# Four layers, two samples per core: second-layer products by pairs, mask work on GpSimd, a split first transfer and a new order

### Which function is being tuned?

```python
# layer 0: grouped attention, 32 heads of 8, then + x and a layer norm
scores = q @ k.T / sqrt(8) + mask;  x = layer_norm(softmax(scores) @ v @ Wo + bo + x) * gamma + beta
# layer 1: channels attend to channels (256 x 256, 16 heads of 8 over the 128 tokens)
m = mask.astype(x.dtype)                       # (b, 1, 256)
xm = x * m;  n = sum(m);  mean = sum(xm) / n;  var = sum(xm * xm) / n - mean * mean
xn = (xm - mean) / sqrt(relu(var) + 1e-5) * m  # the masked instance norm
# softmax(q k / sqrt(8)) gives the mean of v and of v * v, so a mean and a standard deviation
x = std * xn + mean_of_v
# layer 2: attention, 16 heads of 16, gated by tanh(gate), added to x
# layer 3: token shift, five mixes with tanh, a scan over the 128 tokens
#          (a + w * s), a norm by groups of 8, a gate, then a second norm and the last feed-forward:
x = x + sigmoid(xr @ Wr.T) * (square(relu(xk @ Wk.T)) @ Wv.T)   # the sigmoid is made of a tanh
```

### What does the change do?

Layer 1's products are issued by pairs of units (8 matmuls, 8 blocks a lane, each after 2 exponentials) where it was fours. The first transfer goes in two halves, with a semaphore each, and the first product waits for the second half only ahead of its second part; lane 1's turned input is requested ahead of lane 0's masks. The mask columns and the masked input `XM1` are computed by GpSimd and not by DVE. The table load for the last tanh is no longer issued by lane 1 right after the logarithm and exponential of the second norm; it comes with the first tanh that needs it. All four order strings are new; TensorE's holds 32 dummies (52 before), of them one ahead of the first product of lane 0 where six were.

```diff
@@ -62,10 +62,10 @@
 MIX_TILES = (3, 2)
 
 ORDER = {
-    "pe": "0wwwww1w0010010010ww1000101001wwwww0010w0001010001001w01w000111001110w10w011w01w0w1101w00w111w01001101ww00w1001wwww010010101000010w0101010www11wwwww101ww11111011111001111101w110001w0ww10w0110100001101011101www101000001000101010011011110010110100010101110110111011w010w0111",
-    "act": "00101000010010010010101000011010110011011111101110000000000000001011111101101111111011010101110000001111010101010000100010111100111101011010110011",
-    "pool": "01011010000001011101110",
-    "dve": "0000001100010001000010010010101100111101111100111000000011001000001100111110101001011111111111110000000011110110101000101111100100000101011010010110100010011100001110101010111011101100100100110101011101001101111",
+    "pe": "1w00010011000ww100100100ww1www0010w0001010000w10w110w01110001011010w0110101w10100w111010w10w101w00w100100100010100010100010w000101001101111101111111111w1111101111000w10ww10w01101000w101w01011101wwww101000001000010110101110001110100000111011110110111011w0100111",
+    "act": "00101000011000010010011000101100110011011110111110000000000000000011111011111101111111010101110000001111010101001000010001101111110011011010101011",
+    "pool": "100100111001000001101011110",
+    "dve": "0001000011001000000000101111010011011111100110000001010010000110011111010001101111111111110000000011110110101000101111100100000101011010010110100000111000011001101011011111101100100100101101011110011001111",
 }
 
 
@@ -80,13 +80,13 @@
     "act_l2": "hi2q x2_sb exp_done2:4 o_raw2 ot2_sb",
     "act_l3": "xxt3:2 wd3 vrep3:1 ew3:2 ws3 keys3 vrep3b:1 r3 vrep3c:2 values3 g3_sb vch3 gw3 sq3 log3 grs3 kk3:2 tr3",
     "dve_l0": "lo0:2 qt0_sb kt0_sb c_var max_read0:4 nm0 c_hat m0_sb n_valid kt1_sb o_norm0 var0 x1",
-    "dve_l1": "lo1q qt1_sb xm1 max_read1:8 nm1 m1_sb mean1 o_norm1 var1 x2",
+    "dve_l1": "lo1q qt1_sb max_read1:8 nm1 m1_sb mean1 o_norm1 var1 x2",
     "dve_l2": "lo2q qt2_sb max_read2:2 nm2 m2_sb o_norm2 x3",
     "dve_l3": "sx3 xm3 t53:1 xw3 t53b:2 ruk3 gt3 bon3 pr3_last att3 y3 x4:2 sx4 xkr3:2 kk3b:2 done",
-    "pool_l1": "c_rstd rstd0 xn1",
+    "pool_l1": "c_rstd rstd0 xm1 xn1",
     "pool_l3": "x53:4 pr3:3 xr3",
 }
-ALONE = ("lv3 m0_in xc_in mx_in out_stored opened mask_set mask_odd m_split lo1k lo2k exp_scores0 exp_done0 pv_done0 "
+ALONE = ("mk lv3 m0_in xc_in mx_in out_stored opened mask_set mask_odd m_split lo1k lo2k exp_scores0 exp_done0 pv_done0 "
          "exp_scores1 exp_done1 pv_done1 exp_scores2 pv_done2 xh3 xh3_t xnt3 var3 rstd3 a3 sc3 xr3_last dve pool").split()
 PLACE = {name: 0 for name in ALONE}
 GROUP = {name: name for name in ALONE}
@@ -242,6 +242,7 @@
         lane_sem = [{name: groups[c][g] for name, g in GROUP.items()} for c in range(B)]
         bias_in = ctx.enter_context(nc.semaphore("bias_in"))
         wq0_in = ctx.enter_context(nc.semaphore("wq0_in"))
+        wq0b_in = ctx.enter_context(nc.semaphore("wq0b_in"))
         w0_in = ctx.enter_context(nc.semaphore("w0_in"))
         km_in = ctx.enter_context(nc.semaphore("km_in"))
         w1_in = ctx.enter_context(nc.semaphore("w1_in"))
@@ -315,10 +316,11 @@
                 sp.dma_start(MXR[:, c, :], mask1[c].broadcast_to([P, D])).then_inc(lane_sem[c]["mx_in"], 16)
 
             W_O0, W_L2, W_L3 = W_COLS["o0"][0], W_COLS["kv2"][0], W_COLS["maa1"][0]
-            sp.dma_start(FQ[:, :, :], first_q).then_inc(wq0_in, 16)
+            for n, landed in enumerate((wq0_in, wq0b_in)):
+                sp.dma_start(FQ[:, n, :], first_q[:, n, :]).then_inc(landed, 16)
             sp.dma_start(FKV[:, :, :], first_kv).then_inc(w0_in, 16)
+            sp.dma_start(CXT[:, :, :], turned).then_inc(cxt_in, 16)
             lane_masks(0)
-            sp.dma_start(CXT[:, :, :], turned).then_inc(cxt_in, 16)
             lane_masks(1)
             lane_rest(0)
             sp.dma_start(W1[:, :], w1).then_inc(w1_in, 16)
@@ -408,8 +410,11 @@
                 pe.wait_ge(wq0_in, 16)
                 if c:
                     pe.wait_ge(cxt_in, 16)
-                project(bank(2)[:, 0:D], [CXT[:, NC + n, :] if c else FQ[:, n, 0:P] for n in range(NC)], [FQ[:, n, P:P + D] for n in range(NC)],
-                        bias=row("bq0")).then_inc(sem["proj0"], 1)
+                mm(bank(2)[:, 0:D], CXT[:, NC, :] if c else FQ[:, 0, 0:P], FQ[:, 0, P:P + D], start=True, stop=False)
+                pe.wait_ge(wq0b_in, 16)
+                mm(bank(2)[:, 0:D], CXT[:, NC + 1, :] if c else FQ[:, 1, 0:P], FQ[:, 1, P:P + D], start=False, stop=False)
+                pe.wait_ge(bias_in, 16)
+                mm(bank(2)[:, 0:D], ONES[:, :], row("bq0"), start=False, stop=True).then_inc(sem["proj0"], 1)
                 yield bank(0)
                 pe.wait_ge(w0_in, 16)
                 project(bank(3)[:, 0:P], [CXT[:, n, :] if c else FKV[:, n, 0:P] for n in range(NC)], [FKV[:, n, P:P + P] for n in range(NC)],
@@ -582,10 +587,11 @@
                         last = mm(bank(u % 2)[:, D * k:D * k + D], KT1[rows_, c, 4 * k + tt_, :], QT[rows_, c, tt_:8:4, :], start=True, stop=True)
                     last.then_inc(sem["exp_scores1"], 1)
 
-                def products1(tt_):
-                    pe.wait_ge(sem["exp_done1"], 4 * tt_ + 4)
+                def products1(two):
+                    tt_, j0 = two // 2, 2 * (two % 2)
+                    pe.wait_ge(sem["exp_done1"], 2 * two + 2)
                     for half in range(2):
-                        for jj in range(4):
+                        for jj in (j0, j0 + 1):
                             last = mm(PB[32 * jj:32 * jj + 32, 4 * c + 2 + tt_ // 2, D * (tt_ % 2):D * (tt_ % 2) + D],
                                       V1[:, c, H1 * half + 4 * tt_ + jj, :], PROB[:, c, (4 * tt_ + jj) % 8, D * half:D * half + D],
                                       start=(half == 0), stop=(half == 1))
@@ -600,37 +606,45 @@
                 yield bank(2)[:, D:2 * D]
                 scores1(3)
                 yield bank(2)[:, D:2 * D]
+                products1(0)
+                yield bank(2)[:, D:2 * D]
                 scores1(4)
                 yield bank(2)[:, D:2 * D]
                 scores1(5)
                 yield bank(2)[:, D:2 * D]
-                products1(0)
+                products1(1)
                 yield bank(2)[:, D:2 * D]
                 scores1(6)
                 yield bank(2)[:, D:2 * D]
                 scores1(7)
                 yield bank(2)[:, D:2 * D]
+                products1(2)
+                yield bank(3)[:, D:2 * D]
                 scores1(8)
-                yield bank(2)[:, D:2 * D]
+                yield bank(3)[:, D:2 * D]
                 scores1(9)
-                yield bank(2)[:, D:2 * D]
-                products1(1)
+                yield bank(3)[:, D:2 * D]
+                products1(3)
                 yield bank(3)[:, D:2 * D]
                 scores1(10)
                 yield bank(3)[:, D:2 * D]
                 scores1(11)
                 yield bank(3)[:, D:2 * D]
+                products1(4)
+                yield bank(3)[:, D:2 * D]
                 scores1(12)
                 yield bank(3)[:, D:2 * D]
                 scores1(13)
                 yield bank(3)[:, D:2 * D]
-                products1(2)
+                products1(5)
                 yield bank(3)[:, D:2 * D]
                 scores1(14)
                 yield bank(3)[:, D:2 * D]
                 scores1(15)
                 yield bank(3)[:, D:2 * D]
-                products1(3)
+                products1(6)
+                yield
+                products1(7)
                 yield bank(0)
                 pe.wait_ge(sem["o_raw1"], at("o_raw1", 1))
                 turn_back(range(4), 2)
@@ -1007,14 +1021,14 @@
                 for u in range(16):
                     act.wait_ge(sem["exp_scores1"], u + 1)
                     if u >= 8:
-                        act.wait_ge(sem["pv_done1"], (u - 8) // 4 + 1)
+                        act.wait_ge(sem["pv_done1"], (u - 8) // 2 + 1)
                     exponential(PROB[:, c, u % 8, :], bank(u % 2)).then_inc(sem["exp_done1"], 1)
                     yield
                     if u == 11:
-                        act.wait_ge(sem["pv_done1"], 2)
+                        act.wait_ge(sem["pv_done1"], 4)
                         copy_products(0).then_inc(sem["o_raw1"], 1)
                         yield
-                act.wait_ge(sem["pv_done1"], 4)
+                act.wait_ge(sem["pv_done1"], 8)
                 copy_products(1).then_inc(sem["o_raw1"], 1)
                 yield
                 act.wait_ge(sem["mean1"], at("mean1", 1))
@@ -1129,8 +1143,6 @@
                 exponential(bank(1)[:, 0:D], RB[c], scale=-0.5).then_inc(sem["grs3"], 1)
                 yield
                 reciprocal_root(2)
-                if c == 1:
-                    table(TANH_EXP)
                 yield
                 affine(1, "ln2w", "ln2b")
                 yield
@@ -1181,9 +1193,21 @@
```

(27 more changed lines are left out.)

### What does the profiler show before the change?

How to read it: one execution, slowest core, us unless ns; L and a number is a source line. 1 busy time by engine, 2 the same in 40 slices (tenths; PEclk the granted TensorE clock), 3 DMA queues, 4 the chain that set the end, 5 groups by cost and what they waited for, 6 DMA issues and landing times.

```text
span 158.0 us, 3136 instructions; the slowest of 8 cores (155.4 to 158.0 us)
## 1 busy us (share of the span) xinstructions
PE 136.8 (87%) x1228; PEld 89.8 (57%) x1228; DVE 114.1 (72%) x250; ACT 98.2 (62%) x204; POOL 31.9 (20%) x64
## 2 busy tenths in 40 slices
PE   6799898999988979897998669678999999998780
PEld 1585454555644535333354446556889787995670
DVE  6039999856579998993025798553977999997770
ACT  2157789987994536787997516477674594604720
POOL 8601000000100010005840000000605854212300
PEclk9999999999999999999999999999999999999997
DMA  5999995000000000000000000000000000000001
GB/s 142 197 326 368 239 293 181 6 4 2 0 4 0 0 0 4 0 0 4 0 0 4 0 0 4 0 0 2 4 2 2 0 0 0 4 0 0 0 33 37
DMA packets 3749, 7.36 MB, mean 47 GB/s; under 512 B 1075, under 2 KB 2323, under 8 KB 3478
## 3 DMA queue, kind: packets, MB, share of 16 engines
q1 hardware_dynamic: 3444, 7.12, 15.6%
q10 hardware_dynamic: 290, 0.04, 0.2%
HBM read 6.89 MB, written 0.26 MB: 45 GB/s over the span
## 4 chain that ended last, share of the span: by engine, by line
PE 46%; DVE 27%; ACT 16%; issue 5%; DMA 3%; ACTq 0%
PE PB L361 14%; DVE NM L1398 11%; ACT PROB L879 6%; PE PB L385 4%; PE PB L802 3%; PE PB L739 3%; DMA FQ<-in_first_q 3%; PE PB L589 3%; PE PB L582 2%; ACT PB L866 2%; ACT OTT L866 2%; ACT L874 2%; PE PB L480 2%; PE PB L390 2%; PE PB L768 2%
## 5 line engine op out<-in xcount | busy, mean ns | idle before, releaser
L879 ACT ACTIVATE PROB<-PB 128x512 f32<-128x512 f32 x56 | 31.0, 596 | 6.4 <-PE PB L582 3.9
L1398 DVE TENSOR_REDUCE NM<-PB 128x4 f32<-128x1024 f32 x16 | 18.6, 1218 | 0.2 <-PE PB L565 0.2
L857 PE MATMUL PB<-OPEN 128*128 128x512 bf16 (+1 forms) x52 | 14.6, 360 | 1.4 <-DVE OPEN L1239 1.4
L866 ACT ACTIVATE PB<-M 128x512 f32<-128x512 f32 (+1 forms) x18 | 14.0, 787 | 2.3 <-DVE NM L1304 1.8
L866 ACT ACTIVATE QN<-PB 128x512 f16<-128x512 f32 (+1 forms) x10 | 6.0, 597 | 11.0 <-PE PB L361 5.7
L1215 POOL TENSOR_TENSOR PROB<-PROB,XNT 128x256 f32<-128x256 f32 x8 | 5.7, 734 | 31.1 <-DVE PROB L1511 31.1
L874 ACT ACT_TABLE_LOAD x7 | 9.0, 1283 | 3.2 <-issue 3.1
L866 ACT ACTIVATE OTT<-PB 128x512 f32<-128x512 f32 (+1 forms) x16 | 8.2, 514 | 4.3 <-PE PB L480 2.0
L1220 POOL TENSOR_TENSOR PROB<-PROB,OTT 128x512 f32<-128x512 f32 x6 | 8.1, 1351 | 13.1 <-DVE PROB L1538 8.7
L361 PE MATMUL PB<-PROB,W 128*128 128x128 f32 (+2 forms) x72 | 10.4, 283 | 0.1
L1538 DVE TENSOR_TENSOR_SCAN PROB<-WS,PROB 128x512 f32<-128x512 f32 x8 | 10.2, 1283 | 0.1
(11 more groups left out here) (230 smaller groups left out, 310.2 us busy)
## 6 DMA issues: line engine op xcount, KB each, us to landing
W<-in_wall SPq DMA_DIRECT2D x1, 2272.0 KB
W<-in_wall SPq DMA_DIRECT2D x1, 1024.0 KB, 8.5
SEL<-in_sel SPq DMA_DIRECT2D x1, 640.0 KB
XC<-in_xc_in SPq DMA_DIRECT2D x2, 256.0 KB, 6.9
FQ<-in_first_q SPq DMA_DIRECT2D x1, 384.0 KB, 4.3
FKV<-in_first_kv SPq DMA_DIRECT2D x1, 256.0 KB, 4.1
M<-in_masks SPq DMA_DIRECT2D x2, 128.0 KB, 5.9
CXT<-in_turned SPq DMA_DIRECT2D x1, 256.0 KB, 6.9
```

What stands on the lines that cost most here:

```text
L857: mm(free, OPEN[:, 0:P], OPEN[:, 0:free.shape[-1]], start=True, stop=True)
L866: return act.activation(o, a, ACT.Copy, scale=scale)
L879: return act.activation(o, a, ACT.Exp, **more)
L1398: dve.tensor_reduce(NM[:, c, 16 * a + 8 * p:16 * a + 8 * p + 8].rearrange("p (t u) -> p u t", u=4)[:, j0:j0 + 2, :], pair(2 * (n % 2)).rea ...
```

### What were the times without the change?

| | |
|---|---|
| time, median of 3 | 159.54 us (158.31 to 159.8) |
| profiled execution: its own time, its span | 159.82 us, 158.0 us (slowest of cores at 155.4 to 158.0) |
| busy: PE, DVE, ACT, GpSimd | 136.8, 114.1, 98.2, 31.9 us |
| chain of waits: PE, DVE, ACT, issue, DMA | 46%, 27%, 16%, 5%, 3% |
| DVE maxima of layer 1 (L1398), 16 | 18.6 us |
| dummies (L857), 52 | 14.6 us |
| products of layer 1 (L589), 128 matmuls | 8.6 us |
| table loads (L874), 7 | 9.0 us |
| granted clock, mean, of the cores | 0.994 to 1.000 |

### What was expected?

It took the kernel as bound by a chain that keeps changing engines (PE 46%, DVE 27%, ACT 16%), none full. Gains of 2.4 us less 0.3 us for the start made 2.1 us, so 157.4 us, range 155.0 to 160.2.

### Faster or slower?

Run time went up by 1.2%.

The changed kernel takes 161.04 us (median of 4, 160.63 to 163.13) against 159.25 us before: ratio 1.0121, 95% interval 1.007 to 1.0173. It is slower by 1.2%; 157.4 us was forecast, and the range ended at 160.2.

The account below looks back on a forecast made before the run.

Parts of the forecast that it names:

- Half of the last block comes before the last exponential, 0.5 us gained: Layer 1's products: half of the last block of 1.07 us would run before the last exponential, 0.5 us gained.
- Shorter blocks feed ACT better, 0.3 us gained: Layer 1: shorter product blocks between the scores should feed ACT better, estimated 0.3 us gained.
- The masked input off DVE to GpSimd, 0.6 us gained.: Lane 0's masked input on the chain (0.32 us) and lane 1's in DVE's row of maxima both go, about 0.6 us.
- One table load put off, 0.2 us gained: The 1.28 us load ends at 148.62, DVE's work on the same rows begins at 148.44: 0.2 us gained, no more.
- Fewer dummies, 0.7 us gained: TensorE: 20 of 52 dummies fewer, several of them on the chain, estimated 0.7 us gained.
- The start: 0.1 us gained by halves, 0.3 lost by missing dummies.: First transfer in halves gives 0.1 us; almost no early dummies may prolong TensorE's slow stretch, charged 0.3 us.
- The sign of the warning: At the start, almost no dummies may keep TensorE longer at its lower clock level: a loss, charged 0.3 us.
- The "four" first products of the prediction: At the start, the first four 256-column products took 2.05 us, the same form 1.11 us later on.
- The strongest way to the other side: TensorE at its lower clock level without dummies, reordered queues blocking: 4 us lost, 161.2 us; slower by over 1%: 0.15.

### Why was the prediction wrong?

The main cause: issuing layer 1's products by pairs of units doubles the time that TensorE spends on them, 8.6 to 16.0 us busy, because four small matmuls ran at a time only where they wrote four different groups of 32 output partitions, and a pair writes two. The pairs alone, put into the kernel before, made it 2.95% slower (ratio 1.0295, interval 1.0242 to 1.0347), more than the 1.21% of the whole change.

- **"Half of the last block comes before the last exponential, 0.5 us gained"** is the step that failed. I halved the block's time with its matmuls (8 of them before, in 16 records, not 16 as I wrote). A block of 4 matmuls took 1.06 us, one of 8 had taken 1.07. In each, every group of output partitions has two fp32 matmuls (four records) to do one after the other. And there are now twice as many blocks, whose added time stands in no term of the sum. With the pair's matmuls spread over four groups (and their sums over the two halves left out) a block took 0.64 us, and the stage of the products fell from 17.42 to 15.25 us, 0.6 us below the 15.85 of the kernel before. That is about the gain that I had forecast, at a price of the block that pairs of units don't have, and the new orders have a part in it. The Trainium skill, "TensorE: Matmul & The Clock Gate", section "Why this matters for your kernels", says that small-M matmuls run concurrently when each lands in its own column group; the trace agrees, with two at once in a pair and four in a block of four.
- **"Shorter blocks feed ACT better, 0.3 us gained"** failed with it. Twice the time in products lets the scores come late: with the pairs alone put into the kernel before, ACT waited 8.1 us for them and not 3.9, DVE 1.8 us and not 0.2.
- **The masked input off DVE to GpSimd, 0.6 us gained.** It left the chain, and the piece of DVE was gone, but DVE's row of maxima grew all the same, 24.38 to 25.30 us. The slow products have a part in that: with the pairs alone the row took 26.21 us, and with the pair's matmuls spread over four groups, in the changed kernel, 24.79. No run measured this move alone.
- **One table load put off, 0.2 us gained**, is borne out as far as the rows go: ACT's activation, which stood behind the load, now begins with its twin on DVE, and the tail from layer 3's first residual sum to DVE's end became 0.4 us shorter (13.62 to 13.20 us). No run measured the move alone, and the new orders have a part in it.
- **Fewer dummies, 0.7 us gained** was wrong in its reasoning. I took the pieces on the chain as a price and nothing else. Taking the 15 dummies in the products' stretch out of the kernel before made it 3.7% slower: the granted clock fell to 0.50, the lower of the two levels (1.2 GHz), on two cores from 64 us on and on the others, for a shorter time, between 72 and 84 us. The changed kernel kept 1.00 there. With the same few dummies, the less time the products took, the more cores fell: none at 16.0 us busy, two of eight at 10.7 (the pair's matmuls spread over four groups), six of eight at 8.6 (blocks of four again, 170.49 us). So the slow pairs seem to hide what the missing dummies cost. That they do it by keeping TensorE busy is argued and not shown: the kernel before held 1.00 with 3.27 and 3.13 of 4 us busy (64 to 72 us, core 1). What the dummies cost or give in the changed kernel as a whole no run measured.
- **The start: 0.1 us gained by halves, 0.3 lost by missing dummies.** No gain shows: the median core's first query copy came at 10.12 to 10.88 us in four kernels with the split transfer and at 9.97 to 11.13 us in four with the transfers and first dummies of before. The slowest core lost, 12.29 to 12.57 us where it was 10.75 to 11.53: the next transfer lands later than TensorE wants it (a wait of 0.53 us on the slowest core of the changed kernel), and the durations of the lower clock level last past 10 us. With the transfers put back all eight cores had their start within 1.0 us and the time was 160.16 us (ratio 1.0067, interval 1.0031 to 1.0104, which overlaps that of the whole change). The sign of the warning was right, the cause was named wrongly: with six dummies back ahead of the first product the spread was as wide as without, 9.55 to 12.33 us. (The "four" first products of the prediction are four records, of two matmuls; the comparison of the times stands.)

How the 1.2% comes about: from the first query copy to DVE's end the median core takes 1.4 us more. It loses 0.9 us in the maxima and 1.6 us in the products, and gains 0.4 us ahead of them and 0.6 us behind. The slowest core sets the time, and it lies 1.65 us above the median core (median over the executions), where it lay 1.0 and 1.35 us above it in the kernel before on two chips; that adds a few tenths. With the pairs in place the rest of the change is a gain, 1.0121 against 1.0295 for the pairs alone. Without the pairs, with blocks of four again, it is a loss as it stands: 170.49 us, with the clock fallen on six cores.

The strongest way to the other side, as I put it, was the clock falling for want of dummies and queues that block each other, 4 us lost against 2.4 gained. It gave 161.2 us (the sum is 161.1), and 161.04 was measured, but the number is luck: over the products' stretch, 64 to 88 us, the granted clock stayed at 1.00 on all eight cores.

### What carries over to other kernels?

Before a block of small matmuls is cut, count what each group of 32 output partitions has to do one after the other: here that set the block's time, 0.21 us for each record, and not the number of matmuls. A busy time that doubles at an unchanged count and mean is the sign of lost overlap. A dummy is priced only by taking it out: its piece on the chain says what it costs, not what the clock does without it. The slowest of eight cores, not the median, tells what a change at the first transfers did, and the start of one execution is no measure of it: kernels with the same start had medians 1.2 us apart.

### What did the runs show of the hardware?

- Program order inside a block of products had no effect: with both halves of two groups put ahead of the other two groups in a block of four units of the kernel before, four records ran from the first 50 ns and the block took 1.08 us, not 1.6. The Trainium skill, "TensorE: Matmul & The Clock Gate", section "The mechanism", has matmuls start and end strictly in program order; the records here show otherwise for different groups (that the compiler reorders them isn't ruled out), and the measurement decides.
- The clock fell on some cores and not on others that ran the same instructions: in the changed kernel with blocks of four again the mean granted clocks were 0.915 to 1.000, and the spans 158.1 to 167.0 us. TensorE was busy 3.50 of 4 us ahead of the fall on core 1 (60 to 64 us), and 3.81 of 4 us in the changed kernel, where it held; but core 3 with blocks of four had the same 3.50 and kept its clock, and the kernel before kept it on core 1 at 3.27 and 3.13 of 4 us (64 to 72 us). The Trainium skill, "TensorE: Matmul & The Clock Gate", section "What's actually happening", ties the clock to how busy the engine has been: the first pair of rows agrees, the other two leave it open.
- In the changed kernel with six dummies ahead of the first product, a wait of 1.94 us for one transfer at 6 to 8 us on core 0 was followed by a granted clock of 0.57 over the next 4 us. On core 5 of the changed kernel the records of 8 to 12 us had the durations of the lower level while the granted clock read 1.00: there only the durations tell.
